# Embedding row and domain number side by side: one gather of 257 words in place of two gathers

**Profiler page.** One profiled execution on the slowest core, in us unless ns is written; L12 is line 12 of the kernel. 1 busy time (PEld: TensorE's weight loads), 2 busy tenths in 40 slices (PEclk: granted clock), 3 DMA queues, 4 the chain that ended last, 5 costly groups with the idle time before them and its releaser, 6 DMA issues.

```text
span 414.5 us, 5220 instructions
## 1 busy us (share of the span) xinstructions
PE 379.7 (92%) x1840; PEld 296.9 (72%) x1840; DVE 344.0 (83%) x647; ACT 218.4 (53%) x354; POOL 53.2 (13%) x51
## 2 busy tenths in 40 slices
PE   0484969999999899999999999999999999999994
PEld 0363767655678788766887888875788887888883
DVE  2189897999998889999987789998866547899996
ACT  3134455573343449686342459853434149948850
POOL 6721271000102710000001010000001000010000
PEclk9996968999999999999999999999999999999999
DMA  2394010002000100000010000000010000000002
GB/s 72 95 365 170 0 51 0 2 0 102 2 0 2 38 14 1 0 2 0 0 53 0 2 0 2 0 3 0 0 51 2 2 0 1 2 0 1 2 1 101
DMA packets 4905, 11.77 MB, mean 28 GB/s; under 512 B 1552, under 2 KB 1936, under 8 KB 4496
## 3 DMA queue, kind: packets, MB, share of 16 engines
q1 hardware_dynamic: 3600, 9.34, 6.0%
q0 software_dynamic: 1280, 2.11, 1.8%
HBM read 9.35 MB, written 2.10 MB: 28 GB/s over the span
## 4 chain that ended last, share of the span: by engine, by line
PE 80%; DVE 8%; POOL 4%; ACT 3%; issue 2%; DMA 1%; ACTq 0%; DVEq 0%
PE pf L1894 18%; PE pa L1894 14%; PE pf L2064 10%; PE pa L1986 5%; PE pa L1887 5%; PE pa L2064 3%; PE pf L2040 3%; PE pa L1900 2%; PE pf L2041 2%; PE pf L2042 2%; PE pf L2044 2%; PE pf L1887 2%; POOL rs L407 2%; PE pa L1927 2%; PE pa L1959 2%
## 5 line engine op out<-in xcount | busy, mean ns | idle before, releaser
L2064 PE MATMUL pf<-wf,ring 128*128 128x256 f32 x192 | 44.0, 380 | 0.0
L2064 PEld LDWEIGHTS pf<-wf,ring 128*128 128x128 f32 x192 | 36.1, 190 | 6.3 <-issue 1.3
L413 POOL TENSOR_TENSOR msz<-msz,vecs 128x4 f32<-128x4 f32 x4 | 5.4, 1352 | 158.9 <-ACT msz L539 158.9
L556 ACT ACTIVATE sact<-pf 128x512 f32<-128x512 f32 (+1 forms) x18 | 10.7, 597 | 27.6 <-PE pf L1894 27.6
L2040 PE MATMUL pf<-w_lo,ring_r 128*128 128x256 f32 x72 | 22.8, 316 | 1.1 <-DVE ring_r L1205 1.0
L1894 PE MATMUL pf<-fx_hi,wup_lo 128*128 128x512 f32 x66 | 21.3, 404 | 0.2 <-DVE ring L1199 0.2
L1894 PE MATMUL pf<-fx_hi,wup_hi 128*128 128x512 f32 x66 | 20.8, 395 | 0.0
L1894 PE MATMUL pf<-fx_lo,wup_hi 128*128 128x512 f32 x66 | 20.7, 395 | 0.0
L572 ACT ACTIVATE ring_i<-pf,b 128x512 int32<-128x512 f32 x24 | 16.2, 684 | 7.9 <-PE pf L1894 7.1
L2041 PE MATMUL pf<-w_hi,ring_r 128*128 128x256 f32 x72 | 20.2, 280 | 0.0
L2042 PE MATMUL pf<-w_hi,ring_r 128*128 128x256 f32 x72 | 20.1, 279 | 0.0
(11 more groups left out here) (309 smaller groups left out, 1083.7 us busy)
## 6 DMA issues: line engine op xcount, KB each, us to landing
out<-resid SPq DMA_DIRECT2D x8, 256.0 KB, 2.0
wup_lo_raw<-w_up SPq DMA_DIRECT2D x1, 1408.0 KB, 8.5
wf_lo_raw<-w_f SPq DMA_DIRECT2D x1, 1024.0 KB, 11.9
wf<-w_f SPq DMA_DIRECT2D x1, 1024.0 KB, 4.8
wqkv_lo_raw<-w_qkv SPq DMA_DIRECT2D x1, 768.0 KB, 4.3
w_lo_raw<-w SPq DMA_DIRECT2D x1, 768.0 KB, 10.0
wmix<-w_mix SPq DMA_DIRECT2D x1, 512.0 KB, 5.6
wexp_lo_raw<-w_exp SPq DMA_DIRECT2D x1, 256.0 KB, 2.7
```

What stands on the lines that cost most here:

```text
L2064: mm = nc.tensor.matmul(FPS[c][t // 2][:, (t % 2) * D:(t % 2 + 1) * D], F[c].hq[:, g % 4, t * P:(t + 1) * P], wf2[:, g, :], start=(g == 0 ...
```

**Starting point.**

- median of 3 runs: 417.75 us (415.5 to 418.32)
- the profiled execution: time, span: 416.58 us, 414.5 us
- TensorE (PE) busy: 379.7 us, 92% of the span
- VectorE (DVE) busy: 344.0 us, 83%
- ScalarE (ACT) busy: 218.4 us, 53%
- GpSimd (POOL) busy: 53.2 us, 13%
- mean granted TensorE clock: 0.979
- of the chain that ended last: PE 80%, DVE 8%, POOL 4%, ACT 3%, issue 2%, DMA 1%

**Task.**

```python
base = emb_table[token_ids]        # 50257 x 256, f32
dom = domain_map[token_ids]        # 50257, int32: which of 8 domains
out = base
for d in range(n_domains):
    mask = (dom == d)[..., None]
    expanded = einsum('bsd,ed->bse', base, W_exp[d])
    corr = einsum('bse,de->bsd', expanded, W_proj[d])
    out = out + 0.1 * corr * mask
...
h = out
h = h + attention_and_gated_ffn(layernorm(h))
h = h + quantised_ffn(layernorm(h))
```

**Modification.** The host puts table and domain map side by side, as rows of 257 words. One gather for each tile of 128 tokens brings both into `rows`, and `base` and the domain numbers are views of it with a step of 257 words. `hn` stays over the same place with a step of 256, so `token_norm` waits also until `dom_cols` is read. Buffers behind `rows` move by 8 words. The lists of calls of all engines are in another order, in many places over the whole kernel; below are those of the beginning.

```diff
-            v.base = at("base" + tag, base_at, [P, TT * D])
-            v.hn = v.base
+            v.rows = at("rows" + tag, base_at, [P, TT, D + 1])
+            v.row_doms = v.rows[:, :, D].bitcast(i32)
+            v.base = v.rows[:, :, 0:D]
+            v.hn = at("hn" + tag, base_at, [P, TT * D])
...
         @block.gpsimd
-                    pool.indirect_dma_start(A[c].base[:, t * D:(t + 1) * D], None, emb,
+                    pool.indirect_dma_start(A[c].rows[:, t, :].bitcast(i32), None, emb,
                                             bass.IndirectOffsetOnAxis(ap=ids_sb[:, j:j + 1], axis=0)).then_inc(got_rows[c], 16)
...
             pool.wait_ge(ld_ids, 16)
-            gather_doms(0)
             gather(0)
             gather(1)
-            gather_doms(1)
...
             token_norm(0)
+            gather(2)
             token_norm(1)
-            gather(2)
-            gather_doms(2)
             z_root(0)
             token_norm(2)
-            gather_doms(3)
+            ln2_root(0)
             gather(3)
-            ln2_root(0)
...
         @block.scalar
-            high_part(wexp_hi, wexp_raw, ld_exp, exp_hi_ok)
             high_part(wproj_hi, wproj_raw, ld_proj, proj_hi_ok)
             token_in(0, 0)
             token_in(0, 1)
+            high_part(wexp_hi, wexp_raw, ld_exp, exp_hi_ok)
             domain_rows(0)
...
         @block.vector
             def doms(c):
-                dve.wait_ge(got_doms[c], 16 * TT)
+                dve.wait_ge(got_rows[c], 16 * TT)
...
-                nc.vector.tensor_copy(A[c].dom_cols[:, :, :], dom_all[:, c * TT:(c + 1) * TT].unsqueeze(2).broadcast_to([P, TT, P])
+                nc.vector.tensor_copy(A[c].dom_cols[:, :, :], A[c].row_doms.unsqueeze(2).broadcast_to([P, TT, P])
...
             def token_norm(c, i):
                 dve.wait_ge(rstd1_ok, c + 1)
+                dve.wait_ge(dom_cols_ok, c + 1)
...
-            low_part(wproj_lo, wproj_raw, wproj_hi, proj_hi_ok, proj_lo_ok)
             doms(0)
-            low_part(wexp_lo, wexp_raw, wexp_hi, exp_hi_ok, exp_lo_ok)
             token_lo(0, 0)
             token_lo(0, 1)
+            low_part(wexp_lo, wexp_raw, wexp_hi, exp_hi_ok, exp_lo_ok)
+            doms(1)
+            low_part(wproj_lo, wproj_raw, wproj_hi, proj_hi_ok, proj_lo_ok)
             mask(0, 0)
...
         @block.tensor
-            domains(0)
             token_in(0, 0)
             token_in(0, 1)
             pe.wait_ge(exp_lo_ok, 1)
             expand(0, 0)
+            domains(0)
             expand(0, 1)
+            domains(1)
             token_in(1, 0)
             token_in(1, 1)
...
             expand(1, 0)
             expand(1, 1)
-            domains(1)
             norm_in(0, 0)
             norm_in(0, 1)
+            correct(1, 0)
+            correct(1, 1)
             pe.wait_ge(qkv_lo_ok, 1)
             k_heads(0, 0)
-            correct(1, 0)
-            correct(1, 1)
...
-        "emb": a["L0_tok_emb_table"],
-        "dommap": a["L0_tok_domain_map"].reshape(-1, 1),
+        "emb": np.concatenate([a["L0_tok_emb_table"].view(np.int32), a["L0_tok_domain_map"].reshape(-1, 1)], axis=1),
```

More of the change, by code:

```diff
@@ L122, in lm_tower_kernel @@
         keyz = [sb(f"keyz{i}", [P, KD, CH]) for i in range(2)]
-        main = region("attn_area", 13320)
-        side = region("ffn_area", 14344)
+        main = region("attn_area", 13328)
+        side = region("ffn_area", 14352)
         FULL = [P, KD, CH]
@@ L175, in f @@
             return 4 * n
[L177 to L184, removed]
+        A_main = attention_views("", main + f(7168), main + f(8200), main + f(12296), main + f(10248), main, main + f(1024),
+                                 main + f(2048), main + f(3072), main + f(4096), main + f(5120), main + f(6144), main + f(9224))
+        A_side = attention_views("_b", side, side + f(3080), side + f(9224), side + f(1032), side + f(10256), side + f(4104),
+                                 side + f(5128), side + f(11280), side + f(6152), side + f(7176), side + f(12304), side + f(8200))
+        F_side = feed_views("", side, side + f(1032), side + f(3080))
+        F_main = feed_views("_b", main + f(7168), main + f(10248), main)
+        wf2 = at("wf2", side + f(10256), [P, KF, D])
+        wf1_hi = at("wf1_hi", side + f(12304), [P, KD, FF], fp32r)
         pa = [ctx.enter_context(nc.psum_tensor(f"pa{i}", [P, CH], fp32)) for i in range(4)]
@@ L830, in _ @@
             gelu_left(1, 5)
+            gelu_right(1, 5)
             z_mean(2)
             gate_tanh(3, 1)
[L833 removed]
+            quantised(1, 7)
             segment_number(1, 7)
[L835 removed]
+            gelu_left(1, 6)
             attn_out(3, 0)
+            gelu_right(1, 6)
             attn_out(3, 1)
[L838 to L839 removed]
+            z_split(2, 0)
+            z_split(2, 1)
             gelu_left(1, 7)
@@ L863, in _ @@
             up_silu(3, 0)
+            up_silu(3, 1)
+            n_in(2, 0)
+            up_silu(3, 2)
+            n_in(2, 1)
             act3_split(3, 0)
[L865 to L868, removed]
             act3_split(3, 1)
@@ L886, in _ @@
             act3_split(3, 5)
+            gelu_left(2, 0)
+            gelu_right(2, 0)
+            gelu_left(2, 1)
+            gelu_right(2, 1)
+            quantised(2, 2)
+            quantised(2, 3)
+            segment_number(2, 2)
+            segment_number(2, 3)
             gelu_left(2, 2)
             gelu_right(2, 2)
-            segment_number(2, 3)
-            quantised(2, 3)
             gelu_left(2, 3)
+            gelu_right(2, 3)
+            quantised(2, 4)
             segment_number(2, 4)
-            quantised(2, 4)
-            gelu_right(2, 3)
             gelu_left(2, 4)
             gelu_right(2, 4)
+            segment_number(2, 5)
             quantised(2, 5)
-            segment_number(2, 5)
-            segment_number(2, 6)
+            quantised(2, 6)
             gelu_left(2, 5)
             gelu_right(2, 5)
+            n_in(3, 0)
+            n_in(3, 1)
+            segment_number(2, 6)
             gelu_left(2, 6)
             gelu_right(2, 6)
-            n_in(3, 0)
-            n_in(3, 1)
-            quantised(2, 6)
             quantised(2, 7)
@@ L1319, in _ @@
             token_sums(0)
+            mask(1, 0)
             token_squares(0)
@@ L1326, in _ @@
             token_norm(0, 1)
-            mask(1, 0)
             mask(1, 1)
-            low_part(wpw_lo, wpw_raw, wpw_hi, pw_hi_ok, pw_lo_ok)
-            norm_split(0, 0)
+            masked_split(1, 0)
+            masked_split(1, 1)
             dve.wait_ge(zeroed, 3)
             conv_first(0, 0)
+            token_y(0, 0)
+            norm_split(0, 0)
             norm_split(0, 1)
-            masked_split(1, 0)
-            masked_split(1, 1)
             conv_first(0, 1)
@@ L1355, in _ @@
             key_scans(0, 1)
+            key_value(0, 0)
             token_norm(1, 0)
-            token_norm(1, 1)
+            value_scans(0, 0)
             queries(0, 0)
             queries(0, 1)
+            token_norm(1, 1)
+            key_value(0, 1)
             query_keys(0, 0)
             query_keys(0, 1)
-            halo_save(0)
-            keep_ks(0)
+            conv_silu(0, 0)
+            conv_first(1, 0)
             norm_split(1, 0)
             norm_split(1, 1)
-            conv_silu(0, 0)
+            low_part(wpw_lo, wpw_raw, wpw_hi, pw_hi_ok, pw_lo_ok)
             conv_silu(0, 1)
-            key_value(0, 0)
             denominators(0)
+            inverse_denominators(0)
+            keep_ks(0)
             conv_split(0, 0)
-            key_value(0, 1)
-            inverse_denominators(0)
             conv_split(0, 1)
-            value_scans(0, 0)
+            numerators(0, 0)
+            conv_first(1, 1)
             value_scans(0, 1)
-            numerators(0, 0)
+            halo_save(0)
+            keep_kvs(0)
             numerators(0, 1)
+            token_y(0, 1)
             normalise(0, 0)
+            keys(1, 0)
             normalise(0, 1)
-            keys(1, 0)
+            conv_tap(1, 1, 0)
+            key_scans(1, 0)
             less_value(0, 0)
+            less_value(0, 1)
+            token_y(1, 0)
             keys(1, 1)
-            less_value(0, 1)
-            key_scans(1, 0)
-            key_scans(1, 1)
             gated(0, 0)
             gated(0, 1)
-            conv_first(1, 0)
-            keep_kvs(0)
             gated_value(0, 0)
+            key_scans(1, 1)
             gated_value(0, 1)
@@ L1445, in _ @@
             z_diagonal(0)
-            mask(2, 0)
-            mask(2, 1)
             z_norm(0, 0)
@@ L1451, in _ @@
             z_split(0, 1)
-            local_less_attn(1, 1)
+            mask(2, 0)
+            mask(2, 1)
             masked_split(2, 0)
             masked_split(2, 1)
+            local_less_attn(1, 0)
             mix_product(1, 0)
+            local_less_attn(1, 1)
             mix_product(1, 1)
             mix_sum(1, 0)
```

(175 more changed lines are left out.)

460 lines of the change are left out of this document (204 added, 256 removed).

**Outcome.** The edit saved 0.64% of the run time.

| | before | after |
|---|---|---|
| median (20 runs each) | 418.94 us (415.5 to 419.28) | 415.53 us (414.73 to 416.85) |
| ratio, 95% interval | | 0.9936 (0.9922 to 0.995) |
| the profiled execution: time, span | 416.58 us, 414.5 us | 416.60 us, 414.8 us |

The change makes the kernel 0.64% faster: 2.7 us of the 417.75 us that stood before the prediction. The runs of one kernel spread over 2 to 4 us, and the two profiled executions happen to lie at the low end of before and the high end of after; so totals are compared by the ratios of many runs, and traces only stage by stage.

The account below looks back on a forecast made before the run. The prediction took GpSimd's gather chain to bound the start and TensorE to set the pace behind the first 60 us. Gains of 4.1 + 2 = 6.1 us took 417.75 to 411.6 us, range 406.5 to 416.

Parts of the forecast that it names:

- the chain of four domain gathers: At the start on GpSimd: four gathers issued ahead of the first row gather leave the path, 7.98 - 2.59 = 5.39 us.
- about 4.1 us are left at the mask: Gain left at chunk 0's mask after the weights' low part (0.68 us) and the domain broadcast (0.6 us) join the path.
- The exposed low part: Low part of the expansion weights, formerly out of the way, now straight ahead of the first product: 0.68 us lost.
- the broadcast: Broadcast of the domain numbers moves from idle time to between two products: 0.6 us lost.
- the correction of chunk 1 filling the gap: From 30 to 40 us, chunk 1's correction products come ahead of the keys and fill TensorE's gap: 2 us, an estimate.
- the sum 4.1 + 2: Whole forecast gain: 4.1 us left at the mask plus 2 us from the filled gap, 6.1 us.
- the rival: New order adds 3 us of TensorE waiting per 100 over 300 us: 9 us outweigh 5.39, 421.4 us; slower by over 1%: 0.06.

**Why the prediction missed, and what held.**

The forecast was 6.1 us of gain (411.6 us); measured were 2.7 us (ratio 0.9936, 0.9922 to 0.995). The main cause: the change also reorders the engines' lists over the whole kernel, and their part behind 48 us costs 0.85 to 0.90%, about 3.7 us (2.4 to 4.9). With the merged gather, the new lists up to 48 us and before's behind, the kernel took 0.9851 of before (0.9811 to 0.9891), a gain of 6.2 us; with the new lists behind 48 us as well, 0.9936. The same step under before's first 48 us went from 0.9897 to 0.9987.

Point by point:

- That the chain of four domain gathers, 5.39 us, leaves the path: held. With four unread gathers put back ahead of the rows the kernel was 5.3 us slower than after (4.1 to 6.5), so the late start goes to the end in full.
- That about 4.1 us are left at the mask: held on the mean. In the traces of before and after 3.1 us were left, but the six traces with the new lists up to there and the early start begin the mask's second half at 18.87 us on the mean, the two of before at 22.98 us: 4.1 us. The exposed low part (0.61 us) and the broadcast (0.45 us) came as priced. What differs between single executions is the twelve expansion products, 4.4 to 5.4 us with the new lists and 4.5 and 5.1 us in before. Not foreseen was that GpSimd's power for chunk 0 (`rs`, which the normalisation reads), next on the path, took 3.04 us in the trace of after against 1.70 us in that of before. With the merged gather alone and before's lists the whole kernel gained 4.3 us (2.9 to 5.7).
- That 2 us more come from the correction of chunk 1 filling the gap from 30 to 40 us: the gap was filled (TensorE busy 7.06 of 10 us, 4.30 before), and the new lists up to 48 us are worth 2.0 us (0.8 to 3.3). With that step alone undone the kernel was 4.6 us slower than after. That the 2.0 us measured meet the 2 us forecast is in part luck, since they are the worth of the whole new order up to 48 us and the forecast put its 2 us, an estimate without a sum, on the filled gap alone.
- The step that failed: the sum 4.1 + 2 ended there and had no term for the other new lists. Without those behind 48 us the gain was 6.2 us, against the sum's 6.1. They stood only in the rival, as 9 us spread over 300 us. What the runs showed in its place is a cost of 3.7 us, and not spread: from chunk 1's last transposes at about 100 us to the end the kernel before, the kernel after, and the merged gather with before's lists or either mixture of the lists took 310.4 to 310.9 us.

Where the cost lies: 2.4 to 2.6 us stand between VectorE's scans of chunk 0's keys, at about 47 us, and the head sums, sixteen products of TensorE at 52 to 57 us that wait for chunk 0's queries. That stretch took 8.90 us in after and 6.28 us with before's lists behind 48 us, and with before's lists ahead of it 9.30 us and 6.88 us (there 0.6 us are `token_y` of chunk 0, which only this mixture of the lists has behind 48 us and ahead of the head sums). Another 1.0 us is TensorE waiting more between the head sums and about 104 us (1.44 us idle against 0.46, alike with either list ahead), and under 0.3 us is behind that.

In the first stretch VectorE works off its list almost without a break, in order: in the new list the second half of chunk 1's normalisation ran at 53.01 us, behind value product, value scan and queries, while the power that it needed had ended at 48.06 us, and TensorE waited 3.17 us. The Trainium skill, "TensorE: Matmul & The Clock Gate", table at its head, says that the queues of ScalarE, VectorE and GpSimd are strict FIFO; this trace agrees with it.

Which calls make that stretch long: the two value products and the value scan of chunk 0, about 2.6 us of VectorE's work ahead of the queries' products that the head sums need. The place of the normalisation doesn't: with it in one piece the transposes came earlier (49.39 us in place of 53.79), but the head sums then waited 3.90 us for the queries, the stretch took 8.77 us, and the time stayed (0.9954). With the first value product and the scan put ahead of the queries in the fastest kernel it grew from 6.28 to 8.18 us, and the time from 0.9851 to 0.9893 (intervals overlapping). With all three calls behind the queries in the new list, and the normalisation in one piece, it fell to 7.08 us.

The time of this last kernel stays open: it didn't fall (0.9943 against 0.9936). In its profiled execution TensorE then needed 2.7 us more for the same products at a lower granted clock; that this takes the gain back in every execution is not shown.

**What to carry to other kernels.**

When a diff moves work and also reorders in-order lists, price them apart: a gain at the head arrives at the end one for one where TensorE sets the pace, but each stage whose order changes needs its own term, from the wait that ends last there. A wait that one operation leaves is often taken over by its neighbour in the same list, so look at what the next product needs before moving a call. To find where a loss lies, cut both traces at the same work (here the key scans, the head sums and a transpose), not at the same microsecond, and hold a difference of two single traces against further executions of the same lists before giving it a cause.

**What the runs showed of the hardware.**

- The issue of a gather of 128 rows took 0.94 to 0.96 us in most cases (20 of 32 in before, 11 of 16 in after), with 0.30 us between two, whether a row had 4 bytes (the domain numbers), 1024 or 1028; from issue to landing the medians were 2.4 us, 2.8 us and 2.9 us. The Trainium skill, "DMA: Bandwidth & Descriptors", section "Anatomy of one DMA — SWDGE (gpsimd) path", gives about 2.0 us fixed plus bytes / 436e3 us, by which, as an estimate, 128 KB add 0.3 us. The traces show 0.4 to 0.5 us more for them, and 2.4 us for the 512 bytes of domain numbers where that fit has 2.0 us; here the measurement decides.
- TensorE's first products ran at about half the later pace under a full granted clock. In after, four expansion products from 14.60 us and four of the second half from 17.72 us took 1.91 and 1.72 us; before had 1.91 us for four from 19.02 us, but 1.08 us for four from 21.45 us. The granted clock reads 1.00 in all these stretches. How long the lower pace lasted differs between executions: with the same lists up to there the second four took 1.09 to 1.72 us in six traces, so it isn't put down to the order.
- GpSimd's power of 128x8 for chunk 0 took 1.70 us in both traces of before and with before's lists up to 48 us ahead of the new ones, and 3.03 to 3.36 us in the eight others, after among them, where it lies on the chain of waits. No run tells what sets it.
